# Keys times edge queries: from TensorE products to elementwise ACT and DVE work and one product of ones

## What was changed

The keys are multiplied by the edge query, one number for each partition, on ACT (first chunk of features) and DVE (second chunk, with the first added). One fp32 product of a 128 x 128 matrix of ones with the 256 columns of the result sums over partitions and puts the sum on all of them. It stands behind the third chunk's `type_sums` instead of in front of the gate sums. DVE's wait for the deviation (`std0`) with its reciprocal is put behind the rows of chunk 2, and the type and pair rows of chunk 3 follow it, ahead of the wait for `gate_e`. GpSimd no longer makes `eq_b`; `ones` grows to 128 partitions.

```diff
--- before.py
+++ after.py
@@ -95,7 +95,7 @@
         gate_oh = at("gate_oh", [P, EC, GATES * DSTM], F32R, GATE_ROWS)
         type_oh = at("type_oh", [P, ONES_RING, 2 * P], F32, ONES)
         iota = at("iota", [P, D], F32, IOTA)
-        eq_b = at("eq_b", [P, 2, 2, P], F32, KEYS)
+        k_eq = at("k_eq", [P, 2, 2, P], F32, KEYS)
         k_te = at("k_te", [P, 2, P + 2], F32, KEYS + 2048)
         q_t = at("q_t", [P, 2, P], F32, KEYS + 3104)
 
@@ -132,7 +132,7 @@
         fold = sb("fold", [P, P])
         zeros = sb("zeros", [P, HALF], BF16)
         ones_r = sb("ones_r", [SPLIT_ROWS, P], F32R)
-        ones = sb("ones", [SPLIT_ROWS, P])
+        ones = sb("ones", [P, P])
         low_row = sb("low_row", [SPLIT_ROWS, 1])
         mix_w = sb("mix_w", [P, MIXC])
         gate_w = sb("gate_w", [GATES * DSTM, GATES * DSTM])
@@ -195,7 +195,7 @@
         table = sb("table", [P, 3])
 
         names = """ld_head ld_wv ld_split ld_u ld_vt ld_rows ld_bias3 stored
-            iota_ready ident_ready eq_ready mix_w_ready gate_w_ready warm_ready eps_ready
+            iota_ready ident_ready ek_ready mix_w_ready gate_w_ready warm_ready eps_ready
             mean0 ssq0 std0 rstd0 cen0_ready cen0_turned h_t_ready norm_ready gate_z gate_e dstm_rows gate_hi_rows gate_lo_rows
             pair_rows type_rows type_n_rows type_n_rows_v t_half t_used t0_taken t1_taken g_done g_taken s_done s_taken
             v_parts_hi v_parts_lo kq_done kq_taken kq_turned kq_t_ready qk_done v_done v_hi v_lo
@@ -278,10 +278,7 @@
             same_m = fold[:, 96:112].rearrange("p (o m) -> p o m", o=1)
             pool.wait_ge(S["ld_head"], 16)
             comp = smalls[:, COMP:COMP + 2 * BASES].rearrange("p (b o) -> p b o", o=1)
-            pool.tensor_copy(k_te[:, :, P:P + 2], smalls[:, EK:EK + 4].rearrange("p (c t) -> p c t", t=2)).then_inc(S["eq_ready"], 1)
-            for t in range(2):
-                pool.tensor_copy(eq_b[:, :, t, :], smalls[:, EQ + t:EQ + 4:2].rearrange("p (c o) -> p c o", o=1)
-                                 .broadcast_to([P, 2, P])).then_inc(S["eq_ready"], 1)
+            pool.tensor_copy(k_te[:, :, P:P + 2], smalls[:, EK:EK + 4].rearrange("p (c t) -> p c t", t=2)).then_inc(S["ek_ready"], 1)
             link(pool.memset(gate_w[:], 0.0))
             n = GATES * DSTM
             for col in range(GATES):
@@ -290,7 +287,7 @@
                     link(pool.affine_select(out=cols, in_=cols, compare_op=ALU.not_equal, fill=value, base=-DSTM * row,
                                             pattern=[[-1, DSTM]], channel_multiplier=1))
             link(pool.memset(ones[:], 1.0))
-            pool.tensor_copy(ones_r[:], ones[:]).then_inc(S["gate_w_ready"], 1)
+            pool.tensor_copy(ones_r[:], ones[0:SPLIT_ROWS, :]).then_inc(S["gate_w_ready"], 1)
             low_of = (4, 5, ROW_OF_BIAS[0] + 1, ROW_OF_BIAS[1] + 1)
             link(pool.tensor_tensor(low_row[:], ident[0:SPLIT_ROWS, low_of[0]:low_of[0] + 1],
                                     ident[0:SPLIT_ROWS, low_of[1]:low_of[1] + 1], ALU.add))
@@ -354,9 +351,12 @@
             act.activation(kq[:], ps_a[:], ACT.Copy, scale=rstd[:, 0:1]).then_inc(S["kq_taken"], 1)
             weighted(2)
             act.wait_ge(S["kq_turned"], 1)
-            act.wait_ge(S["eq_ready"], 3)
+            act.wait_ge(S["ek_ready"], 1)
             act.copy(k_te[:, :, 0:P], ps_x[:, 0:2 * P].rearrange("p (c n) -> p c n", c=2)).then_inc(S["kq_t_ready"], 1)
             act.copy(flat(q_t[:]), ps_x[:, 2 * P:D]).then_inc(S["kq_t_ready"], 1)
+            act.wait_ge(S["kq_t_ready"], 1)
+            for t in range(2):
+                act.activation(k_eq[:, 0, t, :], k_te[:, 0, 0:P], ACT.Copy, scale=smalls[:, EQ + t:EQ + t + 1]).then_inc(S["kq_t_ready"], 1)
             weighted(3)
             act.wait_ge(S["ld_split"], 16)
             act.wait_ge(S["low_row_ready"], 1)
@@ -532,13 +532,15 @@
                               ALU.subtract, ALU.mult).then_inc(S["gate_z"], 1)
             type_rows(1)
             pair_rows(1)
-            dve.wait_ge(S["std0"], 1)
-            dve.reciprocal(rstd[:, 0:1], std[:, 0:1]).then_inc(S["rstd0"], 1)
             dve.wait_ge(S["dst_key"], 1)
             low5 = iota[:, 0:DSTM].rearrange("p (o m) -> p o m", o=1).broadcast_to([P, EC, DSTM])
             dve.tensor_tensor(gate_oh[:, :, 0:DSTM], low5, spread(keys[:, 4, :]), ALU.is_equal).then_inc(S["dstm_rows"], 1)
             type_rows(2)
             pair_rows(2)
+            dve.wait_ge(S["std0"], 1)
+            dve.reciprocal(rstd[:, 0:1], std[:, 0:1]).then_inc(S["rstd0"], 1)
+            type_rows(3)
+            pair_rows(3)
             dve.wait_ge(S["gate_e"], 1)
             link(dve.tensor_scalar(gate[:, 2, :], gate[:, 1, :], 3e38, 1.0, ALU.min, ALU.add))
             link(dve.reciprocal(gate[:, 1, :], gate[:, 2, :]))
@@ -550,10 +552,14 @@
             dve.wait_ge(S["gate_hi_rows"], 1)
             dve.tensor_tensor(gate_oh[:, :, 2 * DSTM:3 * DSTM], gate_oh[:, :, 0:DSTM].bitcast(F32), spread(gate[:, 4, :]),
                               ALU.mult).then_inc(S["gate_lo_rows"], 1)
-            type_rows(3)
-            for c in range(3, EC):
+            for c in range(4, EC):
                 pair_rows(c)
-            for c in range(4, ACT_CHUNKS):
+            type_rows(4)
+            dve.wait_ge(S["kq_t_ready"], 4)
+            for t in range(2):
+                dve.scalar_tensor_tensor(k_eq[:, 1, t, :], k_te[:, 1, 0:P], smalls[:, EQ + 2 + t:EQ + 3 + t], k_eq[:, 0, t, :],
+                                         ALU.mult, ALU.add).then_inc(S["kq_t_ready"], 1)
+            for c in range(5, ACT_CHUNKS):
                 type_rows(c)
             dve.wait_ge(S["v_parts_hi"], 1)
             dve.tensor_tensor(flat(ht_hl[:, 1, :, :]), flat(h_t), flat(ht_hl[:, 0, :, :]).bitcast(F32),
@@ -761,16 +767,15 @@
             for c in range(4):
                 gate_sums(c)
             pe.wait_ge(S["kq_t_ready"], 2)
-            pe.wait_ge(S["eq_ready"], 3)
+            pe.wait_ge(S["ek_ready"], 1)
             for c in range(2):
                 pe.matmul(ps_a[:, 0:P + 2], q_t[:, c, :], k_te[:, c, :], start=(c == 0), stop=(c == 1))
-            for t in range(2):
-                for c in range(2):
-                    last = pe.matmul(ps_a[:, P + 2 + t * P:P + 2 + (t + 1) * P], eq_b[:, c, t, :], k_te[:, c, 0:P], start=(c == 0), stop=(c == 1))
-            last.then_inc(S["qk_done"], 1)
             for c in range(4, EC):
                 gate_sums(c)
             type_sums(3)
+            pe.wait_ge(S["gate_w_ready"], 1)
+            pe.wait_ge(S["kq_t_ready"], 6)
+            pe.matmul(ps_a[:, P + 2:3 * P + 2], ones[:], k_eq[:, 1, :, :].rearrange("p t n -> p (t n)"), start=True, stop=True).then_inc(S["qk_done"], 1)
             pe.wait_ge(S["g_taken"], 1)
             pe.wait_ge(S["gate_w_ready"], 1)
             n = GATES * DSTM
```

## The program it belongs to

```python
s = sigmoid((edge_attr - idx_bias) * idx_mult)
w = concatenate([s, 1.0 - s], axis=-1)
rk, rq, rv = w @ Ek, w @ Eq, w @ Ev      # Ek, Eq: 2 x 256
k, q, v = x @ Wk, x @ Wq, x @ Wv         # k, q: 128 x 256
A = 2.0 * (q @ k.T)
edge_bias = sum(q[src] * rk, -1) + sum(k[dst] * rq, -1)
A = A.at[src, dst].add(edge_bias)
A = softmax(A / sqrt(512), axis=-1)
M = A @ v + segment_sum(A[src, dst][:, None] * rv, src, 128)
```

## Baseline

| | |
|---|---|
| time, median of 3 runs | 89.94 us (89.92 to 90.11) |
| profiled execution: its own time | 90.33 us |
| profiled execution: span | 88.5 us |
| TensorE matmul busy | 84.2 us (95%) |
| DVE busy | 65.8 us (74%) |
| ACT busy | 55.4 us (63%) |
| GpSimd busy | 8.0 us (9%) |
| share of TensorE in the chain of waits | 93% |
| granted TensorE clock, mean | 0.994 |

### Profiler output for the unedited kernel

One profiled execution on the slowest core, in us unless ns is written; L12 is line 12 of the kernel. 1 busy time (PEld: TensorE's weight loads), 2 busy tenths in 40 slices (PEclk: granted clock), 3 DMA queues, 4 the chain that ended last, 5 costly groups with the idle time before them and its releaser, 6 DMA issues.

```text
span 88.5 us, 1210 instructions
## 1 busy us (share of the span) xinstructions
PE 84.2 (95%) x396; PEld 64.6 (73%) x396; DVE 65.8 (74%) x153; ACT 55.4 (63%) x109; POOL 8.0 (9%) x29
## 2 busy tenths in 40 slices
PE   5999999999999999999999999999999999999970
PEld 3784579688857888898888886788888875676830
DVE  0695999999999899969999998389996017054050
ACT  4669799789888499945899993399700006315200
POOL 6868000000000000000000000600000000000000
PEclk9999999999999999999999999999999999999997
DMA  1897999999999940000660199970000000000003
GB/s 33 212 350 253 387 402 387 388 389 383 370 260 365 387 155 0 0 0 6 217 258 0 34 346 376 383 282 0 0 0 0 7 0 0 0 0 0 0 0 118
DMA packets 8468, 14.94 MB, mean 169 GB/s; under 512 B 1036, under 2 KB 1548, under 8 KB 8463
## 3 DMA queue, kind: packets, MB, share of 16 engines
q1 hardware_dynamic: 8317, 14.74, 47.8%
q10 hardware_dynamic: 146, 0.13, 0.5%
HBM read 14.61 MB, written 0.26 MB: 168 GB/s over the span
## 4 chain that ended last, share of the span: by engine, by line
PE 93%; DVE 2%; issue 1%; ACT 0%; DVEq 0%
PE ps_t L727 17%; PE ps_o L703 5%; PE ps_g L741 4%; PE ps_a L753 4%; PE ps_s L941 2%; PE ps_o L884 2%; PE ps_o L883 2%; PE ps_s L703 2%; PE ps_a L871 2%; PE ps_o L885 2%; PE ps_a L872 2%; PE ps_a L884 2%; PE ps_o L876 2%; PE ps_a L883 2%; PE ps_o L871 2%; PE ps_a L876 2%
## 5 line engine op out<-in xcount | busy, mean ns | idle before, releaser
L502 DVE TENSOR_TENSOR w_lo<-w,w_hi 128x1024 fp32r<-128x1024 f32 x20 | 23.3, 1217 | 0.0
L323 ACT CAST w_hi<-w 128x1024 fp32r<-128x1024 f32 x20 | 19.9, 1071 | 0.0
L727 PE MATMUL ps_t<-pair_oh,type_n 128*128 128x512 f32 x64 | 16.8, 405 | 0.0
L727 PEld LDWEIGHTS ps_t<-pair_oh,type_n 128*128 128x128 f32 x64 | 11.7, 188 | 3.1 <-issue 0.5
L457 ACT ACTIVATE r<-r,neg_mean 128x256 f32<-128x256 f32 x1 | 0.5, 508 | 10.1 <-DVE neg_mean L668 10.1
L484 DVE TENSOR_SCALAR pair_oh<-iota,keys 128x512 fp32r<-128x512 f32 x16 | 6.7, 481 | 0.0
L317 ACT ACTIVATE type_n<-type_oh,norm_hl 128x256 fp32r<-128x256 f32 x14 | 6.2, 501 | 0.6 <-DVE type_oh L489 0.6
L496 DVE TENSOR_SCALAR type_n<-iota,keys,norm_hl 128x256 fp32r<-128x256 f32 x18 | 6.2, 405 | 0.0
L306 POOL TENSOR_TENSOR r<-h_hl 128x256 f32<-128x256 f32 x2 | 1.4, 738 | 47.4 <-DVE h_hl L649 47.4
L703 PE MATMUL ps_o<-zeros 128*128 128x256 bf16 x20 | 4.5, 420 | 1.1 <-DVE zeros L513 1.1
L703 PEld LDWEIGHTS ps_o<-zeros 128*128 128x128 bf16 x20 | 2.8, 147 | 2.2 <-DVE zeros L513 1.1
(11 more groups left out here) (295 smaller groups left out, 186.9 us busy)
## 6 DMA issues: line engine op xcount, KB each, us to landing
w<-in_conv SPq DMA_DIRECT2D x10, 1024.0 KB, 10.5
wkq<-in_wkq SPq DMA_DIRECT2D x4, 256.0 KB, 4.2
wv<-in_wv SPq DMA_DIRECT2D x1, 1024.0 KB, 8.0
w<-in_w SPq DMA_DIRECT2D x1, 1024.0 KB, 7.8
bias<-in_biases SPq DMA_DIRECT2D x1, 256.0 KB, 8.5
out<-h SPq DMA_DIRECT2D x2, 128.0 KB, 1.7
rows<-in_rows SPq DMA_DIRECT2D x1, 132.0 KB
r<-in_x ACTq DMA_DIRECT2D x1, 128.0 KB, 2.4
```

The costliest lines, as they stand in the source:

```text
L323: act.copy(flat(w_hi[:, c, :]), flat(w[:, c, :])).then_inc(done, 1)
L502: dve.tensor_tensor(flat(w_lo[:, c, :]), flat(w[:, c, :]), flat(w_hi[:, c, :]).bitcast(F32), ALU.subtract).then_inc(done, 1)
L727: last = pe.matmul(ps_t[i][:], type_n[:, c % NORM_RING, j, i * P:(i + 1) * P], pair_oh[:, c, :], start=(c == 0 and j == 0), stop=(c == EC ...
```

## On the chip

New time over old: 0.9945, so faster.

| | before | after |
|---|---|---|
| time, median of 20 runs each, the same chips | 90.19 us (89.78 to 90.98) | 89.81 us (89.37 to 90.42) |
| ratio to before | | 0.9945, 95% interval 0.9922 to 0.9967 |
| profiled execution: time, span | 90.33, 88.5 us | 89.48, 87.7 us |
| busy: TensorE, DVE, ACT, GpSimd | 84.2, 65.8, 55.4, 8.0 us | 83.3, 65.9, 55.9, 7.6 us |

The kernel is faster by 0.5% (0.3 to 0.8), about 0.5 us by the ratio; the two medians differ by 0.38 us. The medians of 20 runs replace the 89.94 us of the first three; single runs of either kernel lie over 1 us apart, and the traces show why further down.

What follows compares the result with a forecast made beforehand. TensorE was taken to bound the kernel where the change acts, waits running through it without a gap from 7 to past 27 us. 89.94 - 0.46 saved + 0.06 given back = 89.54 us, range 89.25 to 89.9.

Steps and rivals of the forecast that it cites:

- the price of products: TensorE, 7 to past 27 us: a removed product is worth its own time if what TensorE needs later is ready earlier.
- The sum: TensorE's edge-query products: 0.89 us removed, 0.43 added, 0.46 gained, less 0.06 given back.
- The level: Whole kernel: 89.54 us, reckoned from 89.94 us for the kernel before.
- The price of the new product: TensorE: one fp32 product of 256 columns at 0.43 us, from four of 512 columns at 0.86 each.
- DVE's exchange: DVE: two multiply-adds, about 0.3 us each, against third-chunk rows of 0.4 + 0.3; L564 and L570 unchanged or 0.1 later.
- The danger named as the strongest: DVE's multiply-adds and wait outweigh the filled gap; attention chain from L570 0.6 us later; about 90.3 us; slower 0.07.
- What was given back: TensorE meets DVE at the bias-row product, or at the turn of h1: 0.05 to 0.15 us lost.
- the multiplies: ACT gets two short multiplies, which were said to set no end.
- a rival: Before TensorE's first type sums: GpSimd's copies slow DVE's first small operations, costing up to 0.4 us; no chance given.

## Looking back

### Why the prediction was right

The main cause is the price of products on the engine that was never idle there. Four fp32 products of 128 columns took 0.89 us of TensorE, one of 256 columns takes 0.43, and with the four put back (and all else of the change kept) the stretch from the first key and query product to the last product grew from 78.24 to 78.62 us and the mean of 12 runs from 90.01 to 90.48 us (ratio to the kernel before 0.9971, then 1.0022). The kernel after stands at 0.9945 of the kernel before (0.9922 to 0.9967).

**The sum.** The prediction took 0.89 - 0.43 = 0.46 us from TensorE and gave 0.06 back: 0.40 us. The traces show 0.42 us over that same stretch (78.64 before, 78.22 after); the 20 runs of each kernel show 0.38 us between the medians and 0.5 us by the ratio, with an interval from 0.3 to 0.7. The level was less good than the step: 89.54 us was worked out from 89.94 us, the median of three runs, and 20 runs put the kernel before at 90.19. So the forecast lay 0.27 us under the 89.81 measured, and the fact that 89.81 is still inside the range up to 89.9 owes something to luck. The price of the new product was scaled from products of 512 columns (0.86 us each) and was exact. The Trainium skill, in "FP8 and Floating Point Precision", § TensorE Precision Notes, says that true FP32 takes four passes through the array; the traces agree nearly: 0.86 us for an fp32 product of 512 columns against 0.23 for one of the reduced fp32r type.

**DVE's exchange.** The prediction set two multiply-adds, about 0.3 us each, against the third chunk's rows, 0.4 + 0.3, that could now be made while DVE had waited, and put DVE at the attention scores when it was before, or 0.1 later. It came 0.18 us earlier. The rows were worth 0.70 us, as forecast, and the multiply-adds took 0.52 (from 15.76 to 16.28). The last of DVE's type rows, before and then after:

```profile
16.63 1.14 DVE L489 TENSOR_SCALAR type_oh<-iota,keys 128x256 f32<-128x256 f32 x4
```

```profile
15.49 0.35 DVE L489 TENSOR_SCALAR type_oh<-iota,keys 128x256 f32<-128x256 f32 x1
```

From the first key and query product on that is 16.63 - 6.61 = 10.02 us and 15.49 - 6.17 = 9.32. So the prices were close and the step from them was not: 0.7 against 0.6 already says 0.1 us earlier, and the text said up to 0.1 later.

The danger named as the strongest, that DVE's new work costs more than the filled gap gives, was the right one to name. With DVE's wait for the deviation put back in its old place and the rest of the change kept, DVE came to the scores 0.66 us later, the bias-row product 0.53 and the last product 0.60 us later: that is more than the 0.42 us that the change had brought, and 0.18 us over the kernel before (78.82 against 78.64), where the prediction had priced this outcome at about 0.34 over. With the moved wait alone, in the kernel before, DVE took the scores 0.17 us earlier after standing idle for 0.67, and the last product came when it had before (78.61 us against 78.64).

**What was given back.** The prediction expected 0.05 to 0.15 us lost at the bias-row product, where TensorE would meet DVE, or at the turn (transpose) of `h1`, the layer's result. This step failed in the place and held in the sum by chance. At the bias-row product it was 0.01 or less: that product comes 0.85 us earlier by the times of the traces, where the one in front of it comes 0.86. The bias rows end at 22.87 + 0.68 = 23.55 us and the load that reads them starts at 23.73; with DVE's wait in its old place the load came 0.06 us behind their end. So about 0.12 us of slack was left in the kernel after, an estimate from these two; before it was 24.58 - 24.16 less the same 0.06, 0.36. The 0.04 us was lost elsewhere, in front of the products with the gate weights, which read the gate sums that ACT copies from PSUM, the memory that TensorE writes its results to. The kernel before, then after (timeline, ACT and TensorE's weight loads; the last line of the first is from the chain of waits):

```profile
17.01 0.91 ACT L317 ACTIVATE type_n<-type_oh,norm_hl 128x256 fp32r<-128x256 f32 x2 [0.64 <-DVE type_oh L489]
...
18.07 0.58 ACT L369 COPY r<-ps_g 96x512 f32<-96x512 f32 x1
...
18.70 0.97 PEld L778 LDWEIGHTS ps_s<-gate_w,r 96*128 96x128 f32 x8 [0.19 <-ACT r L369]
...
18.94 0.90 PE ps_s L778 x8
```

```profile
12.01 0.70 ACT L359 ACTIVATE k_eq<-k_te,head 128x128 f32<-128x128 f32 x2
...
16.44 0.91 ACT L314 ACTIVATE type_n<-type_oh,norm_hl 128x256 fp32r<-128x256 f32 x2
...
17.24 0.57 ACT L369 COPY r<-ps_g 96x512 f32<-96x512 f32 x1
...
17.86 0.97 PEld L783 LDWEIGHTS ps_s<-gate_w,r 96*128 96x128 f32 x8 [0.23 <-ACT r L369]
```

Before, ACT's copy starts as TensorE's gate sums end (18.03). After, the gate sums end at 16.69, but ACT is in the weighted rows until 17.35 and starts the copy, which overlaps their end, at 17.24. TensorE's next load waits 0.23 instead of 0.19, and the chain's piece of these products grows from 0.90 to 0.96 us. With the four products put back, TensorE comes 0.46 us later, has no wait there, and the piece is 0.87 us. ACT is last for two reasons, its two new multiplies (0.70 us) and the gate sums that come earlier. The prediction had dismissed the multiplies as setting no end; by the traces they have a part in one, worth about 0.04 us, but no run leaves them out, so their share isn't shown by experiment.

**What was not foreseen.** The two profiled executions differ by 0.86 us, twice the effect, because one began its real work 0.44 us earlier. Reading the gain from the spans would have doubled it. And a rival stood beside the account, that GpSimd's dropped copies were part of the gain, since DVE's first rows came 0.6 us sooner. It would act in front of the stretch measured, so only times can settle it: with the copies moved aside in the kernel before, the ratio was 1.001 (0.9976 to 1.0043) and the fastest run 89.83 us, against 89.78 for the kernel before. Its share is under what these intervals resolve, about 0.3%.

### What to carry to other kernels

Where one engine's work runs through a stretch without a gap, price a change there by the instructions removed, and then check for each engine that feeds it how late it may come: here 0.46 us saved needed DVE's idle 0.99 us to be put to use in the same change, or all of it was lost. Moving a wait behind independent work paid nothing by itself here, and paid when something else took the time that it freed. Compare two traces from the first instruction that both do in the same state, not from the start of the span, and ask where a rival would act: a stretch that starts behind that place can't test it.

### What the runs showed of the hardware that was not expected

**The warm-up products end at different times.** Twenty 256-column products on zeros open the kernel. TensorE's weight loads, the kernel before and then after:

```profile
3.81 1.22 PEld L703 LDWEIGHTS ps_o<-zeros 128*128 128x128 bf16 x6
5.09 0.44 PEld L712 LDWEIGHTS ps_x<-ident,r 128*128 128x128 f32 x2
```

```profile
3.80 0.81 PEld L709 LDWEIGHTS ps_o<-zeros 128*128 128x128 bf16 x6
4.85 0.20 PEld L718 LDWEIGHTS ps_x<-ident,r 128*128 128x128 f32 x2 [0.24 <-issue]
```

The same six loads take 1.22 us in one execution and 0.81 in the other, and the first two of the turn 0.44 and 0.20: the rate doubled, as from 1.2 to 2.4 GHz, before 4.8 us in one and after 5.1 in the other, with TensorE busy without a gap from 1.06 us in the one and 1.05 in the other. The granted clock of the profile reads 1.00 all through in both, so it doesn't show this step. The step moves the lead-in between 6.09 and 7.19 us over the eight kernels; two whose instructions are the same on every engine up to 6.5 us have 6.61 (before) and 7.12 (the moved wait alone). The Trainium skill, in "TensorE: Matmul & The Clock Gate", § What's actually happening, says that the point of the step varies from run to run of the same kernel; these two traces agree, though no kernel was profiled twice.

The three profiled executions with the early step (6.09, 6.17 and 6.25 us of lead-in) happen to be those of the three kernels without GpSimd's copies at their old place, and the five with the late step those of the kernels with them. Eight traces can't tell this from chance, but the times speak for chance: less the ruler and 5.09 us, an estimate, the runs of the kernel before had lead-ins from 6.05 to 7.28 us with the copies, and those with the copies later from 6.10 to 7.28 without them.

**GpSimd's copies stretch DVE's small operations.** Beside the two copies, in the kernel before, and without them, in the kernel after:

```profile
2.99 0.17 DVE L519 TENSOR_SCALAR parts<-head 128x16 int32<-128x16 int32 x1 [1.97 <-DMA head<-in_head]
...
3.23 0.73 POOL L283 COPY eq_b<-head 128x256 f32<-128x256 f32 x2
3.27 0.38 DVE L521 SCALAR_TENSOR_TENSOR keys<-head,parts 128x16 f32<-128x16 int32 x1
...
3.58 0.53 DVE L522 CAST norm_hl<-head 128x16 fp32r<-128x16 f32 x1
...
4.63 0.48 DVE L484 TENSOR_SCALAR pair_oh<-iota,keys 128x512 fp32r<-128x512 f32 x1
```

```profile
2.83 0.22 DVE L519 TENSOR_SCALAR parts<-head 128x16 int32<-128x16 int32 x1 [1.82 <-DMA head<-in_head]
...
3.16 0.17 DVE L521 SCALAR_TENSOR_TENSOR keys<-head,parts 128x16 f32<-128x16 int32 x1
...
3.25 0.17 DVE L522 CAST norm_hl<-head 128x16 fp32r<-128x16 f32 x1
...
4.01 0.48 DVE L484 TENSOR_SCALAR pair_oh<-iota,keys 128x512 fp32r<-128x512 f32 x1
```

DVE began its pair rows 0.62 us later with them (4.63 against 4.01). Of this, 0.16 us is that its input had landed later (the first lines of the two). From that first operation to the pair rows it took 1.64 us before, 1.65 with the copies back and 1.45 with copies and four products back, 1.97 with the copies made twice, and 1.12 to 1.18 in the three kernels without them: about 0.3 to 0.5 us is the copies' cost. The Trainium skill, in "SBUF — State Buffer", § Who interferes with whom, says that a DVE instruction with two SBUF inputs contends with a GpSimd instruction that reads SBUF, and that casts can enter a mode that uses both ports, in which the engine that issues first blocks the other fully. The operation with two inputs that goes from 0.17 to 0.38 us agrees; for the cast, 0.17 to 0.53, no view here shows the mode. At the end the single copies cost nothing that these runs resolve.
